# First maximum through TensorE, x normalized in place, u broadcast before hw, and a new order of loads and products

## The edit

x is loaded straight into the tile that is normalized, in place, so that no slot holds it. The order of the start is another: ScalarE copies u ahead of hw, hT has eight buffers (in the memory that `high` uses later), GpSimd normalizes three groups instead of four, and the split of u into bf16 parts is done in two halves with quad 0's G between them. The first maximum is turned by a TensorE transpose, reduced by VectorE and spread by a TensorE matmul. The lists of 85 loads, the products and VectorE's steps have another order, as has the place of ScalarE's G steps among the chunks.

```diff
 LOADS = """
-k00:0 b02:1 k01:2 b03:3 s041:4 l10:5 s043:6 s042:7 s040:1 s143:3 k12:4 k23:6 k11:5 b13:7 s140:1
-l21:3 s142:0 s141:2 l20:7 k22:1 s240:0 s243:2 s242:3 k33:0 l30:7 s241:2 l31:5 l32:3 l40:7 s362:5
...
+s241:0 k00:1 b02:2 b03:3 s141:4 k01:5 s042:6 s041:7 s040:2 s043:3 l10:6 s143:7 k11:2 s142:3 s242:6
+s140:4 k12:1 s243:5 b13:7 l20:3 l21:4 l30:7 k22:0 l32:4 l31:6 s240:3 s360:5 k23:2 k34:7 s460:3 l52:6
...
 PRODUCTS = """
-10 00 01 21 20 11 30 31 32 12 22 40 42 41 43 23 33 52 53 51 50 44 34 54 60 63 62 65 55 45 74 61 64
...
+10 00 01 21 20 11 30 31 32 22 12 40 41 42 43 33 23 51 50 52 54 34 44 53 61 60 65 55 72 45 70 73 74
...
 VECTOR_ORDER = """
-SSSSSSSS SSSSSSLL SLSESSGS SSLPLSLS SLSSSSSS ESSGSSSS PLLSLSLS LPSLSPLL SELSGLSL LSLPLSSP LLSLPLSS
...
+SSSSSSSS SSSSSSSS ELSGLSLS PLLSLSSS SSSSSSSE SSGLSSSP LLSLSLSL PSLSPLLS LSELSGLS LSPLLSLP SLSPLLSL
...
-G_BEFORE_CHUNK = (3, 7, 16, 29, 39, 51, 69, 81)
+G_BEFORE_CHUNK = (1, 6, 17, 29, 39, 51, 75, 81)
...
+    TOP = (nc.sbuf_usable_end - 4 * NG * GRP * P) // 32 * 32
-        hT = sb("hT", [P, HT, GRP * P])
+        hT = nc.alloc_sbuf_tensor_at("hT", [P, NG, GRP * P], FP32, offset=TOP)
-        high = sb("high", [P, EVACUATED, CHUNK], FP32R)
+        high = nc.alloc_sbuf_tensor_at("high", [P, EVACUATED, CHUNK], FP32R, offset=TOP)
-        x_sb = slots[:, SLOTS - 2:SLOTS, :].rearrange("p s (t f) -> p (s t) f", f=F)
         xn = product_T[:, :].rearrange("p (t f) -> p t f", f=F)
-        NORM_ACT, NORM_POOL = (0, 1, 4, 7), (2, 3, 5, 6)
+        NORM_POOL = (1, 3, 6)
...
-                sp.dma_start(x_sb[:, k * XG:(k + 1) * XG, :],
+                sp.dma_start(xn[:, k * XG:(k + 1) * XG, :],
...
-                if not before and load.slot >= SLOTS - 2:
-                    for g in range(NG // 2 * (load.slot - SLOTS + 2), NG // 2 * (load.slot - SLOTS + 3)):
-                        sp.wait_ge(xn_ready[g], 1)
... (GpSimd)
-            pool.wait_ge(hw_copied, NG)
-            (the split of u, whole)
-            pool.wait_ge(first_max_ready, 1)
-            nc.gpsimd.partition_all_reduce(shift[:, :], first_max[:, :], P, bass.bass_isa.ReduceOp.max)\
-                .then_inc(shift_ready, 1)
-
+            def split_u(h):
+                half = slice(h * HALF, (h + 1) * HALF)
+                pool.wait_ge(hw_copied, (h + 1) * NG // 2)
+                (the same steps on one half)
+            split_u(0)
             nc.gpsimd.memset(f_rest[:, :, :], 0.0).then_inc(G_ready, FREE_QUAD)
-            with pool.Fori(0, T // QT) as q:
+            def make_G(q):
...
+            make_G(0)
+            split_u(1)
+            with pool.Fori(1, T // QT) as q:
+                make_G(q)
... (ScalarE: copy_hw(g) left out between the groups, and normalize(2), (4), (5), (7) between them)
             copy_u(7)
-            copy_hw(7)
+            act.wait_ge(warm_ready, 2)
+            nc.scalar.activation(warm[:, 1:2], warm[:, 0:1], ACT.Exp)
+            for g in range(NG):
+                copy_hw(g)
... (TensorE: project(0) and (1) among transpose_xn and widen_u, the others after widen_u(7))
+            for g in range(2, NG):
+                project(g)
...
-                if first and group.n < 2:
-                    pe.wait_ge(hw_copied, NG)
+                if first and group.n == 1:
+                    pe.wait_ge(scores_ready, 1)
...
-                    pe.wait_ge(u_ready, 1)
+                    pe.wait_ge(u_ready, 1 if c < QUADS // 2 else 2)
...
+            def spread_max():
+                pe.wait_ge(hw_copied, NG)
+                pe.wait_ge(first_max_ready, 1)
+                nc.tensor.transpose(ps[0:1, MAX_BANK, 0:P], first_max[:, :], ident[:, :]).then_inc(max_turned, 1)
+                pe.wait_ge(max_ready, 1)
+                nc.tensor.matmul(ps[:, MAX_BANK, P:P + 1], ones[0:1, :], max_row[0:1, :], start=True, stop=True)\
+                    .then_inc(max_spread, 1)
...
             for stage in stages:
+                if stage.n == 0:
+                    transpose(stages[0])
+                    transpose(stages[1])
+                    spread_max()
+                    ahead = 2
... (VectorE, scores of quad 0)
-                    v.wait_ge(shift_ready, 1)
+                    v.wait_ge(max_turned, 1)
+                    nc.vector.reduce_max(max_row[0:1, :], ps[0:1, MAX_BANK, 0:P], AX.X).then_inc(max_ready, 1)
+                    v.wait_ge(max_spread, 1)
+                    link(nc.vector.tensor_copy(shift[:, :], ps[:, MAX_BANK, P:P + 1]))
```

More of the change, by code:

```diff
@@ L63 @@
 PRODUCT_BANKS, SUMS_BANKS = (5, 6), (4, 7)
+MAX_BANK = 7
 F_COLS, ONE_COL, F_ONE_COLS, U_COLS, N_COLS = slice(0, 3), 3, slice(0, 4), slice(4, 7), 7
@@ L71 @@
 LOADS = """
-k00:0 b02:1 k01:2 b03:3 s041:4 l10:5 s043:6 s042:7 s040:1 s143:3 k12:4 k23:6 k11:5 b13:7 s140:1
-l21:3 s142:0 s141:2 l20:7 k22:1 s240:0 s243:2 s242:3 k33:0 l30:7 s241:2 l31:5 l32:3 l40:7 s362:5
[L74 to L77, removed]
+s241:0 k00:1 b02:2 b03:3 s141:4 k01:5 s042:6 s041:7 s040:2 s043:3 l10:6 s143:7 k11:2 s142:3 s242:6
+s140:4 k12:1 s243:5 b13:7 l20:3 l21:4 l30:7 k22:0 l32:4 l31:6 s240:3 s360:5 k23:2 k34:7 s460:3 l52:6
+s362:4 l40:5 l41:0 l42:1 b35:5 k33:4 l43:0 k44:5 l51:1 k45:0 l50:3 l54:4 s462:2 l65:1 k56:3 l53:2
+b57:6 l61:4 k55:7 k67:6 l64:5 l60:2 l70:4 l63:2 l72:1 l74:7 l03:1 l73:0 k66:4 l62:0 l71:7 l75:0
+l13:5 l76:2 l02:0 k77:2 l06:7 l15:4 l04:6 l27:7 l07:0 l16:3 l05:6 l25:2 l17:1 l37:4 l24:6 l14:0
+l26:3 l46:1 l35:0 l57:5 l36:4 l47:3
 """
 PRODUCTS = """
-10 00 01 21 20 11 30 31 32 12 22 40 42 41 43 23 33 52 53 51 50 44 34 54 60 63 62 65 55 45 74 61 64
-72 70 73 71 75 76 56 05 77 67 66 04 02 07 03 14 06 13 15 17 16 26 27 24 25 35 36 47 46 57 37
+10 00 01 21 20 11 30 31 32 22 12 40 41 42 43 33 23 51 50 52 54 34 44 53 61 60 65 55 72 45 70 73 74
+62 64 63 75 76 71 66 67 06 02 56 04 77 03 15 05 07 16 17 14 13 37 26 24 57 47 25 35 36 46 27
 """
 VECTOR_ORDER = """
-SSSSSSSS SSSSSSLL SLSESSGS SSLPLSLS SLSSSSSS ESSGSSSS PLLSLSLS LPSLSPLL SELSGLSL LSLPLSSP LLSLPLSS
-LSLSELLS GLSLSPLL SLPSLSPL LSLSELSG LSLLSLSL PLSLPLSL PLLPELGL LSLSLLLL PLLPLLPL LPLSLSLL PELGLLLL
-LLSLSLLL LPELGPLL LPLLPLLO LPLLLOLL LLLLPLLP LLPLLOLL LLLLPLLO LLLLLLPL LOLPLLLL LPLLPOOP O
+SSSSSSSS SSSSSSSS ELSGLSLS PLLSLSSS SSSSSSSE SSGLSSSP LLSLSLSL PSLSPLLS LSELSGLS LSPLLSLP SLSPLLSL
+SLSLSELS GLSLSPLL SLPSLSPL LSLSELSG LSLLSLSL PLSLPSLS PLLSLPEL GLLLLLPL LPLLPLLP LSSLLLLL PLLLLLLP
+ELGLLSLS LLPELGLL LPLLOLPL LPLLLPLL PLLPOLPL LLLLPLLO LLLLLLPL LPOLLLPL LLPLLPOL PLLLLLPL LPOOPO
 """
-G_BEFORE_CHUNK = (3, 7, 16, 29, 39, 51, 69, 81)
+G_BEFORE_CHUNK = (1, 6, 17, 29, 39, 51, 75, 81)
 X_AGAIN_AFTER = 44
@@ L221, in main_path @@
     QUADS = T // QT
-    HT = 3
+    TOP = (nc.sbuf_usable_end - 4 * NG * GRP * P) // 32 * 32
     loads, pieces, starts, groups, chunks, stages = schedule(QUADS)
@@ L250, in main_path @@
         warm = sb("warm", [P, 2])
-        hT = sb("hT", [P, HT, GRP * P])
+        hT = nc.alloc_sbuf_tensor_at("hT", [P, NG, GRP * P], FP32, offset=TOP)
         u_rest = sb("u_rest", [P, 2, T])
-        u_first = sb("u_first", [P, T])
         slots = sb("slots", [P, SLOTS, QT * QW])
-        high = sb("high", [P, EVACUATED, CHUNK], FP32R)
+        high = nc.alloc_sbuf_tensor_at("high", [P, EVACUATED, CHUNK], FP32R, offset=TOP)
         low = sb("low", [P, EVACUATED, CHUNK], FP32R)
@@ L280, in main_path @@
         first_max = sb("first_max", [P, 1])
+        max_row = sb("max_row", [P, 1])
         shift = sb("shift", [P, 1])
@@ L285, in main_path @@
         verdict = sb("verdict", [P, 4])
-        x_sb = slots[:, SLOTS - 2:SLOTS, :].rearrange("p s (t f) -> p (s t) f", f=F)
         xn = product_T[:, :].rearrange("p (t f) -> p t f", f=F)
+        assert nc.sbuf_base <= TOP, nc.sbuf_base - TOP
         ps = ctx.enter_context(nc.psum_tensor("ps", [P, 8, 512], FP32))
@@ L325, in main_path @@
         first_max_ready = sem("first_max_ready")
-        shift_ready = sem("shift_ready")
+        max_turned = sem("max_turned")
+        max_ready = sem("max_ready")
+        max_spread = sem("max_spread")
         scores_ready = sem("scores_ready")
@@ L424, in _ @@
                 for t in range(g * GRP, (g + 1) * GRP):
-                    done = nc.gpsimd.tensor_scalar(xn[:, t, :], x_sb[:, t, :], mv[:, t, 0:1], rstd[:, t:t + 1],
+                    done = nc.gpsimd.tensor_scalar(xn[:, t, :], xn[:, t, :], mv[:, t, 0:1], rstd[:, t:t + 1],
                                                    ALU.subtract, ALU.mult)
@@ L429, in _ @@
             pool.wait_ge(const_ready, 2)
-            pool.wait_ge(hw_copied, NG)
[L431 to L443, removed]
-            pool.wait_ge(first_max_ready, 1)
-            nc.gpsimd.partition_all_reduce(shift[:, :], first_max[:, :], P, bass.bass_isa.ReduceOp.max)\
-                .then_inc(shift_ready, 1)
+            def split_u(h):
+                half = slice(h * HALF, (h + 1) * HALF)
+                pool.wait_ge(hw_copied, (h + 1) * NG // 2)
+                rest = uv[:, half, 0]
+                for k in range(3):
```

(77 more changed lines are left out.)

## The program it belongs to

```python
h  = jnp.maximum(_layernorm(x, axis=-1), 0.0)
hw = h @ W
pos = (adj > 0).astype(hw.dtype)            # neg likewise, for adj < 0
h_plus = pos @ hw                           # h_minus = neg @ hw
e_plus  = leaky_relu((h_plus @ a1 + h_minus @ a2)[:, 0], ALPHA)
scores = jnp.where(adj > 0, e_plus[None, :], NEG_INF)   # e_minus for adj < 0
attn = jax.nn.softmax(scores, axis=1)
out = x + attn * adj @ hw
```

## Baseline

| | us |
|---|---|
| median of 3 runs | 434.23 (434.2 to 434.43) |
| profiled execution, its own time | 432.47 |
| span of the profile | 430.6 |
| TensorE matmul busy | 359.5 (83%) |
| VectorE busy | 301.5 (70%) |
| ScalarE busy | 298.0 (69%) |
| GpSimd busy | 49.0 (11%) |

### One profiled run, no edit

The page is one execution under the profiler, slowest core; times in us unless marked ns, Lnnn a source line. Parts: engine busy times, 40 slices in busy tenths (PEclk is TensorE's granted clock), DMA queues, the critical chain, the costliest instruction groups (busy, mean ns, idle before and its releaser), DMA issues.

```text
span 430.6 us, 8006 instructions
## 1 busy us (share of the span) xinstructions
PE 359.5 (83%) x2963; PEld 291.7 (68%) x2963; DVE 301.5 (70%) x605; ACT 298.0 (69%) x353; POOL 49.0 (11%) x90
## 2 busy tenths in 40 slices
PE   0676610923999999999999999999999999999991
PEld 0354510712878887888888888888888888888880
DVE  4834472699789999999867577567665565646574
ACT  1654521331779888888898888889877887887860
POOL 0840321204003004011020001002000000000000
PEclk9998955675999999999999999999999999999996
DMA  8975495277799799996976666766657866840103
GB/s 231 389 263 174 174 358 173 97 229 260 264 346 348 247 294 353 365 304 207 317 230 201 196 199 208 235 208 220 204 157 231 278 201 208 264 135 2 50 0 100
DMA packets 80310, 96.02 MB, mean 223 GB/s; under 512 B 3344, under 2 KB 65936, under 8 KB 80272
## 3 DMA queue, kind: packets, MB, share of 16 engines
q1 hardware_dynamic: 79840, 95.43, 67.9%
q10 hardware_dynamic: 432, 0.07, 0.1%
HBM read 93.39 MB, written 2.10 MB: 222 GB/s over the span
## 4 chain that ended last, share of the span: by engine, by line
PE 48%; issue 40%; ACT 5%; POOL 3%; DVE 2%; DMA 2%; POOLq 0%
PE ps L661 24%; PE ps L644 16%; PE ps L674 3%; PE ps L598 2%; PE ps L608 2%; DMA slots<-in_adj 2%; DVE selected L745 1%; ACT product_T L487 1%; ACT hT L501 1%; POOL G_quad L455 1%; ACT high L562 1%; ACT u_wide L505 1%; POOL cols L436 1%; POOL u_rest L439 0%; ACT hw L511 0%
## 5 line engine op out<-in xcount | busy, mean ns | idle before, releaser
L754 DVE TENSOR_TENSOR low<-ps,high 128x1024 fp32r<-128x1024 f32 x128 | 156.0, 1222 | 77.8 <-ACT high L562 76.2
L562 ACT ACTIVATE high<-ps 128x1024 fp32r<-128x1024 f32 x128 | 130.7, 1021 | 73.1 <-PE ps L644 73.0
L644 PE MATMUL ps<-ident,slots 128*128 128x128 f32 x1024 | 139.1, 281 | 6.3 <-DVE low L754 5.3
L661 PE MATMUL ps<-high,G_high 128*128 128x512 f32 x256 | 112.6, 440 | 32.2 <-DVE G_low L806 32.2
L565 ACT ACTIVATE mask<-high 128x1024 int8<-128x1024 f32 x128 | 135.4, 1057 | 4.1
L644 PEld LDWEIGHTS ps<-ident,slots 128*128 128x128 f32 x1024 | 111.7, 142 | 7.4 <-DVE low L754 5.5
L745 DVE SCALAR_TENSOR_TENSOR selected<-slots,u_wide 128x512 bf16<-128x512 f32 (+1 forms) x112 | 91.3, 857 | 19.6 <-issue 18.9
L661 PE MATMUL ps<-low,G_high 128*128 128x512 f32 x256 | 102.3, 400 | 0.0
L661 PE MATMUL ps<-high,G_low 128*128 128x512 f32 x256 | 101.1, 395 | 0.0
L661 PEld LDWEIGHTS ps<-high,G_high 128*128 128x128 f32 x256 | 49.3, 193 | 38.3 <-issue 32.9
L674 PEld LDWEIGHTS ps<-cols,mask 128*128 128x128 fp8e4 x1024 | 34.0, 96 | 36.0 <-issue 34.4
(11 more groups left out here) (80 smaller groups left out, 146.1 us busy)
## 6 DMA issues: line engine op xcount, KB each, us to landing
slots<-in_adj SPq DMA_DIRECT2D x170, 512.0 KB, 5.3
slots<-in_x SPq DMA_DIRECT2D x4, 512.0 KB, 6.6
x_out<-in_x SPq DMA_DIRECT2D x8, 256.0 KB, 5.8
out<-x_out SPq DMA_DIRECT2D x8, 256.0 KB, 4.5
W_aug<-in_L_gnn_W ACTq DMA_DIRECT2D x1, 64.0 KB, 2.8
a_sb<-in_L_gnn_a ACTq DMA_DIRECT2D x2, 0.5 KB, 4.7
```

What stands on the lines that cost most here:

```text
L562: nc.scalar.activation(high[:, s, :], ps[:, pair:pair + 2, :].rearrange("p b n -> p (b n)"), ACT.Copy).then_inc(first_read, 1)
L644: tr = nc.tensor.transpose(ps[:, pair + j, to:to + P], chunk_block(stage, j, k), ident[:, :])
L661: nc.tensor.matmul(ps[:, product_bank, :], left[:, b, :], right[:, s, at], start=first and j == 0 and m == 0, stop=last and j == CB - 1 an ...
L754: nc.vector.tensor_tensor(low[:, s, :], ps[:, pair:pair + 2, :].rearrange("p b n -> p (b n)"), high[:, s, :].bitcast(FP32), ALU.subtract). ...
```

## Measured

Run time went down by 5.6%.

| | before | after |
|---|---|---|
| median, us | 434.33 (4 runs, 434.2 to 434.82) | 410.35 (4 runs, 409.27 to 410.99) |
| ratio to before | | 0.9443, 95% interval 0.9419 to 0.9468 |
| profiled execution, us | 432.47 | 410.82 |
| span of its profile, us | 430.6 | 409.0 |
| TensorE matmul busy, us | 359.5 | 358.4 |

The kernel is 24.0 us faster by its medians, and its profiled span is 21.6 us shorter. TensorE does the same work, so the time came out of its idle time. The last three rows say where: the second G comes 22.4 us earlier, and from there to the end both kernels take the same time within 0.8 us.

What follows compares the result with a forecast made beforehand. The prediction took TensorE to bound the kernel late, between 120 and 240 us, and to wait for G before that. It summed 434.2 - 25 (second G earlier) + 3 (waits for loads) = 412 us, range 402 to 424.

Steps and rivals of the forecast that it cites:

- The end moves as the second G moves: From quad 1's G (103.12 us before) TensorE hardly stops, so the end should move about as much as that G.
- 25 us off for that G: Quad 1's G was to come at 78 us instead of 103.12, taken as 25 us earlier.
- u at 35 us, the scores of quad 0 at 45, half the split of u at 47: Start of the kernel: estimated times of the last u copy, quad 0's scores and the end of half of u's split.
- The way through TensorE takes 2 us: First maximum: two small TensorE steps and two VectorE reads replace the all-reduce, put at 2 us.
- near 50: Estimated time in us of quad 0's G, after the copies of hw and half of the split of u.
- The 6.56 us ahead of G_quad vanish because quad 0's G leaves the loop: Quad 0's G_quad no longer stands in GpSimd's loop, so the 6.56 us ahead of it were expected to vanish.
- Eight slots instead of six help: Loads at the start: eight slots can be loaded at once, as x no longer sits in two; no separate gain given.
- 27 us from the first G to the second: Quad 1's scoring and VectorE's share of the chunks take about as long as before, 27 us.
- 3 us come back as waits for loads: Loads may not keep up with the earlier second G; 3 us were added back to the time.
- the 310 GB/s that the estimate asked of it: DMA rate needed from the start to have moved 24.2 MB by 78 us.
- The strongest way to end slower: TensorE starves for blocks between 120 and 240 us: Stages with high DMA share start with fewer blocks in hand; TensorE starves 28 us, giving 437 us; slower 0.05 overall.

## Review

### Why the prediction held, and which steps of it did not

The main cause: the second quad's G is written at 81.32 us instead of 103.72, and the rest of the kernel follows it unchanged. Three things brought it forward. ScalarE's last copy of u ended at 37.38 us instead of 49.60, as the copies of hw now come behind it. The first maximum no longer goes through GpSimd's all-reduce, around which that engine sat idle. And VectorE scores quad 0 without other steps in between. Over eight kernels that G came anywhere from 80.7 to 103.7 us, and the span minus its time was always between 326.9 and 329.1 us:

| kernel | second G written | span | difference |
|---|---|---|---|
| before | 103.72 | 430.6 | 326.9 |
| before, maximum through TensorE alone | 96.04 | 423.0 | 327.0 |
| changed, start order of before, with hw between the copies of u | 94.24 | 422.0 | 327.8 |
| changed, all-reduce back | 93.40 | 422.5 | 329.1 |
| changed, lists of before | 90.32 | 418.0 | 327.7 |
| changed, quad 0's G in the loop | 83.34 | 412.1 | 328.8 |
| changed | 81.32 | 409.0 | 327.7 |
| changed, x in two slots | 80.73 | 408.4 | 327.7 |

Point by point, each step of the prediction and what was measured:

- *The end moves as the second G moves.* It does: 22.4 us of that G, 21.6 us of the span. This step carried the forecast of 412 us (410.35 measured). That the sum came so close is in part luck: it took 25 us off for that G, 2.6 too many, and gave 3 us back to waits for loads, 2.2 too many, and the two errors cancel.
- *u at 35 us, the scores of quad 0 at 45, half the split of u at 47.* 37.4, 46.2 (the first maximum written) and 47.0 us. The order of the start is a real cause: with that of before, hw between the copies of u again, the changed kernel's second G came 12.9 us later and it took 422.67 us.
- *The way through TensorE takes 2 us.* It took 3.68 us, as long as the all-reduce's 3.64: the transpose of the maximum stood behind hw's last projections and the first block's transposes. The 48 projections took 7.44 us; they began after 2.85 us in which TensorE was idle, and from 41 to 43 us the granted clock was 0.50, the lower of its two levels (1.2 of 2.4 GHz). Where TensorE was free, with the start order of before, it took 1.71 us. Quad 0's G came at 53.15 us instead of "near 50" for this and the later scores.
- *The 6.56 us ahead of G_quad vanish because quad 0's G leaves the loop.* They vanished, but not for that reason; this step failed in its cause, and the term was right only because the same change also took the all-reduce out. With G back in the loop and the maximum on TensorE, G_quad started 0.76 us behind the operation ahead of it, as soon as its operand was there (412.09 us). With G out of the loop and the all-reduce back, GpSimd sat idle for 7.81 us ahead of the all-reduce and 6.58 us behind it, and the kernel took 423.95 us. The idle time belongs to the all-reduce. Taking it out is worth 7.35 us in the kernel before, where GpSimd had to wait for the first maximum during 6.2 of the 9.47 us ahead of the all-reduce anyway. Putting it back cost 13.5 us of the span (422.5 and 409.0) in the changed one, where the maximum was there first and nothing hides the wait (some 1.2 us of it because u came later in that execution).
- *Eight slots instead of six help.* No run shows it. With x in two slots again, SyncE's queue stood still until 21.16 us where it had gone on at 15.40, and the second G came at 80.73 us all the same, in a profile of the fastest of five executions. That reason falls, for the G; a gain of 2 to 3 us in the time (412.24 us with x in the slots, 0.952 of the kernel before in that series, against 0.9443) stays open.
- *27 us from the first G to the second.* 28.2 us, as before (28.1). The sum 50 + 27 gives 77 us, and the prediction went on with 78.
- *3 us come back as waits for loads.* The term was too large: from the second G to the end the kernel takes 0.8 us longer than before, which two single profiles do not tell from nothing. The DMA kept the 310 GB/s that the estimate asked of it: 25.1 MB by 81.3 us are 309 GB/s. TensorE has one long wait for a load, 12.9 us, but it ends ahead of the second G, and TensorE had to wait for that G anyway, as the changed kernel's timeline of TensorE shows (the last column is the idle time before and what ended it):

```profile
77.10 1.94 PE L659 MATMUL ps<-ident,slots 128*128 128x128 f32 x8 [12.91 <-DMA slots<-in_adj]
81.47 0.77 PE L676 MATMUL ps<-high,G_high 128*128 128x512 f32 x1 [2.43 <-DVE G_low L830]
```

From 81 us on, with the last of the wait for that G, TensorE's waits in the changed kernel add up to 5.9 us, none of them for a load. Its view of waits there (us in total, times, longest):

```profile
PE ps L676 <- DVE G_low L830: 3.0, 3, 2.4
PE ps L647 <- DVE Z_inverse L798: 1.6, 1, 1.6
PE ps L689 <- POOL cols L472: 1.3, 2, 0.6
```

- *The strongest way to end slower: TensorE starves for blocks between 120 and 240 us.* It did not: TensorE was busy 39.09 of 40 us and 80.00 of 80 there, 39.29 and 79.17 before.
- *What the prediction left without a price: the lists.* With the old lists, all four at once, the changed kernel took 419.06 us, its second G 9.0 us later. From that G to the end it took 327.7 us with either set, so no worth of the new order of products and loads shows there; whether the old loads would keep up with a second G at 81 us was not run. What the trace shows to count is that VectorE's new list scores quad 0 without low steps in between. These steps need ScalarE, which under the new start is busy with hw until 48 us, and with the old list VectorE stood idle 6.5 us for them ahead of the first maximum (5.72 and 0.78). So the new start needs the new list of steps.

The parts do not add up. Undone one at a time they cost 12.1 (the maximum), 12.9 (the start order) and 9.0 us (lists) of the second G, 34 us together, where all together gave 22.4. The 2.0 us with quad 0's G back in the loop are no cost of the loop: in that execution u was copied 1.3 us later and hw's projections took 8.77 us instead of 7.44, with the clock at 0.50 until 47 us instead of 43. Each part shortens the same chain, and a part undone exposes what another had hidden, as with the all-reduce's first wait. The start and the lists gain more together than apart: with the maximum on TensorE, the second G came at 96.04 us with both as before (x in the slots and quad 0's G in the loop there too), at 94.24 with the new lists alone, at 90.32 with the new start alone, and at 81.32 with both.

### What to carry to other kernels

Find the one event after which the critical engine hardly stops, and price every edit by what it does to that event's time; here eight kernels lie on one line within 2.2 us. An operation that looks cheap in the busy column (the all-reduce: 0.38 us) can own the idle time on both of its sides, so read what stands before and after it on its own engine. When a start is reordered, the static lists of the other engines must be reordered with it, or one of them waits in the middle of the chain.

### What the runs showed of the hardware

GpSimd's all-reduce over partitions, one element on each, ran 0.38 us, but the engine was idle before it and after it. In the kernel before, 9.47 us passed from its last operation to the all-reduce, the last 3.23 of them after the first maximum was written, and 7.31 us from the clearing of f_rest behind it to the next product. With the all-reduce put back into the changed kernel it was 8.04 us, with the maximum written before they began, and 7.05 us. The clearing itself ran at once, right behind the all-reduce (at 56.47 us there). When GpSimd had been idle for long, nothing of the wait ahead was left. At the end of the kernel before, with 127.92 us of idle time ahead, the second all-reduce starts 0.13 us after its operand is written (427.90):

```profile
427.74 0.16 DVE L849 TENSOR_TENSOR verdict<-verdict 128x1 f32<-128x1 f32 x1
428.03 0.38 POOL L473 PARTITION_ALL_REDUCE verdict<-verdict  x1 [127.92 <-DVE verdict L849]
```

That it is the second is not the reason: in the changed kernel it is the only all-reduce, and it starts 0.14 us after its operand, with 128.34 us of idle time ahead. So at least a part of the wait runs while the engine waits for its operand; from when it runs, these runs do not show.

The Trainium skill's page "GPSIMD Engine Reference" (section "2.1 Instruction dispatch") puts some 6 us on the first call of a freshly loaded kernel, with no instruction to be seen for it. The 8.04 us ahead of the all-reduce put back are idle time that looks like this, and longer. The idle time behind it is no first call: the product that ends it is a TENSOR_TENSOR like those that GpSimd ran until 48.17 us in the same execution. What the engine does in either stretch stays open: in the kernel before, no packet of an instruction queue moved in them.

The same page's table in section "4.1 Engine selection" names GpSimd for a reduction along the partitions. In this kernel the measurement goes the other way: a transpose, a reduction on VectorE and a matmul with ones did it in 1.71 us where TensorE was free and in 3.68 us behind queued work, without those waits.
